# Toeplitz tiles read from two DRAM copies on the SP queue, and the input in four transfers instead of two

## The chip, the cores and the metric

One Trainium2 chip; the kernel runs on all 8 cores, each with its own quarter of the batch and half of the channels, and no core talks to another. The metric is the device time in microseconds (us) of the slowest core. Lower is better.

## The reference

```python
# x: (64, 32, 512) f32; ternary gate/up (1792, 512), down (512, 1792) with scales
W = weights[condition]; y = einsum('bct,bcd->bdt', x, W)         # per-batch channel mix
hidden = silu(y @ gate_w.T) * (y @ up_w.T)
x = x + hidden @ down_w.T
K = 2 * einsum('hn,hnl->hl', Ct, exp(dtA * arange(512))).real      # one 512-tap kernel per channel
u = (causal convolution of x with K, by FFT of length 1024) + x * D; u = u * mask
x = x + quantized(quantized(u) @ quantized(w).T)                   # fp8 values, 512 x 512
```

## The kernel before, in words

**Start.** The input of a core lies in the tile `x_in`, 128 partitions by 4 groups by 512 columns. SP's queue loads `ints`, then groups 0 and 1 in one transfer (L329, 512 KB), then `const`, then the zeros behind the padded kernel (L332). ScalarE's queue loads `cond_in`, groups 2 and 3 (L511), then `param` (L512). PE runs 61 warm-up matmuls (L998) and then `mix()` (L950): 16 matmuls for each group, and the first of a group waits for the transfer that holds it. The fourth group's matmuls finish the four column blocks one after the other. ScalarE copies them to `y_hi` (L517), and VectorE makes `y_lo` (L643). On VectorE, in program order, 16 small steps of an exponential on `param` (L664 to L690) stand ahead of `y_lo`. GpSimd (POOL) issues the feed-forward weights; the first of these transfers (L412) holds gate and up of block 0.

**Feed-forward.** There are 14 blocks j. For each, PE makes gate and up (L959, four groups of four matmuls), ScalarE the silu (L461), VectorE the product (L598), ScalarE its rounded part `h_hi` (L465) and POOL the rest `h_lo` (L352); two blocks later PE adds the down product (L973). VectorE computes the convolution kernel K and the rounding of w1 (L803 to L811) between its products, in an order written out by hand (`side_work`). POOL issues further loads after given blocks (`loads`).

**The convolution kernel.** K is split into two f16 parts (`k_parts`, 16 partitions) and written by SP (L334) to `conv_kernel_padded` in DRAM, laid out as part, group of four channels `hs`, 640 positions, 4 channels. A Toeplitz tile `toep[:, r, hs]` has 128 partitions of 4 KB, and partition p reads the 4 KB that begin p positions (8 bytes each) into the same region. POOL waits for the DRAM write and issues the two tiles of each `hs` after blocks 9, 10, 11 and 12 (L427), eight transfers of 512 KB.

**End.** `convolve(0)` on PE (L1026) uses hs 0 and 1, `convolve(last)` hs 2 and 3, each hs after a wait on its own semaphore. Then come the fp8 split, the last product (L1040), the joining (L1050), and the stores.

Of the kernel before, what the change touches and what calls it, by code (L numbers as in the profile page):

```python
# [12 lines left out]
F16 = mybir.dt.float16  # L13
# [10 lines left out]
P = 128  # L24
# [20 lines left out]
B, CH, T, COND, FF, N_STATE = 64 // BATCH_SPLIT, 32, 512, 16, 1792, 64  # L45
# [4 lines left out]
G = B // GB  # L50
# [3 lines left out]
L2 = 32  # L54
L1 = T // L2
KPAD = T + P
PARTS = 2
PART_PAIRS = [(0, 0), (0, 1), (1, 0)]
HS = 4
NHS = H // HS  # L60
MIX_COLS = GB * H
DOWN_LAG = 2
HBUFS = DOWN_LAG + 1
assert TILES == 2 and G == 2 * TILES and KT == 2 * TILES and G * H * COND == TILES * T and 2 * N_STATE == P and H * L2 == 512 and HS * KT * B * 2 == 512
# [15 lines left out]


def build_program(nc, x_mix, int_in, cond_w, weights, consts, params, late, w1, out):
    kpad = nc.dram_tensor("conv_kernel_padded", [PARTS, NHS, KPAD, HS], F16, kind="Internal")

    with ExitStack() as ctx:
        def sb(name, shape, dt=F32):
            return ctx.enter_context(nc.sbuf_tensor(name, shape, dt))
# [4 lines left out]
        def sem(name):  # L92
            return ctx.enter_context(nc.semaphore(name))
# [25 lines left out]
        x_in = sb("x_in", [P, G, T])  # L119
# [24 lines left out]
        toep = sb("toep", [P, PARTS, NHS, T, HS], F16)  # L144
# [36 lines left out]
        k_parts = sb("k_parts", [L1, PARTS, H * L2], F16)  # L181
        zero_k = sb("zero_k", [PARTS * NHS, P * HS], F16)
# [12 lines left out]
        s_int = sem("cond_and_length_loaded")  # L195
        s_cst = sem("const_loaded")
        s_cw = sem("cond_w_loaded")
        s_x = [sem(f"x_loaded{n}") for n in range(2)]
        s_par = sem("param_loaded")
        s_late = sem("residual_and_scales_loaded")  # L200
        s_w1l = sem("w1_loaded")
# [39 lines left out]
        s_kdr = sem("kernel_in_dram")  # L241
        s_toep = [sem(f"toeplitz_loaded{n}") for n in range(NHS)]
# [45 lines left out]
        def half_cols(n):  # L288
            return slice(n * T // 2, (n + 1) * T // 2)
# [19 lines left out]
        def groups_of(ps):  # L309

            return ps[:, :].rearrange("p (g n) -> p g n", g=G)[:, :, 0:MIX_COLS].rearrange("p g (q b) -> p g q b", b=GB)

# [13 lines left out]
        @block.sync  # L326
        def _(sp):
            sp.dma_start(ints[:, :], int_in).then_inc(s_int, 16)
            sp.dma_start(x_in[:, 0:G // 2, :].rearrange("p g t -> p (g t)"), x_mix[0, :, :]).then_inc(s_x[0], 16)  # L329
            sp.dma_start(const[:, :], consts).then_inc(s_cst, 16)  # L330
            sp.wait_ge(s_zk, 1)
            sp.dma_start(kpad[:, :, T:KPAD, :].rearrange("r g t i -> (r g) (t i)"), zero_k[:, :]).then_inc(s_kdr, 16)  # L332
            sp.wait_ge(s_ksb, 1)
            sp.dma_start(kpad[:, :, 0:T, :].rearrange("r g (a b) i -> a (r g) (b i)", b=L2),  # L334
                         k_parts[:, :, :].rearrange("p r (g n) -> p (r g) n", g=NHS)).then_inc(s_kdr, 16)
            for n in range(2):
                sp.wait_ge(s_fin[0][n], 1)
            sp.dma_start(out[:, 0, :], z[:, 0, :]).then_inc(s_out, 16)
            sp.wait_ge(s_fin[1][0], 1)
            sp.dma_start(out[:, 1, half_cols(0)], z[:, 1, half_cols(0)]).then_inc(s_out, 16)  # L340

            sp.wait_ge(s_out, 16 * 3)

        @block.gpsimd
        def _(pool):
            def load_weights(j):

                pool.dma_start(w_all[:, j, :, :], weights[j, :, :, :]).then_inc(s_w[j], 16)  # L348
# [55 lines left out]
            nc.gpsimd.memset(ones[:, :], 1.0).then_inc(s_one, 1)  # L404
            nc.gpsimd.memset(mix_w[:, :, MIX_COLS:], 0.0).then_inc(s_bd0, 1)
            nc.gpsimd.memset(zero_k[:, :], 0.0).then_inc(s_zk, 1)
# [13 lines left out]
            def load_late():  # L420
                pool.dma_start(late_in[:, :], late).then_inc(s_late, 16)

            def load_toeplitz(hs):
                pool.wait_ge(s_kdr, 32)
                for r in range(PARTS):
                    src = bass.AP(tensor=kpad, offset=(r * NHS + hs) * KPAD * HS, ap=[[HS, P], [1, T * HS]])
                    pool.dma_start(toep[:, r, hs, :, :].rearrange("p t i -> p (t i)"), src).then_inc(s_toep[hs], 16)  # L427

            ahead = [lambda j=j: load_weights(j) for j in range(LOADED_AHEAD, NJ)]
            loads = {0: (ahead[0],), 1: (load_w1,), 2: (ahead[1],), 3: (ahead[2],), 4: (ahead[3],), 5: (ahead[4],), 6: (ahead[5],),  # L430
                     7: (load_late,)}
            loads.update({9 + hs: (lambda hs=hs: load_toeplitz(hs),) for hs in range(NHS)})
            c_by_a()
            for j in range(NJ - 1):
                hidden_low(j)
# [18 lines left out]
        def _(act):  # L454
# [53 lines left out]
                A(abs_xr[:, tt, :], xr[:, tt, :], ACT.Abs, accum_out=x_sum[:, tt:tt + 1]).then_inc(s_xs, 1)  # L508

            act.dma_start(cond_in[:, :], cond_w).then_inc(s_cw, 16)  # L510
            act.dma_start(x_in[:, G // 2:, :].rearrange("p g t -> p (g t)"), x_mix[1, :, :]).then_inc(s_x[1], 16)  # L511
            act.dma_start(param[:, :], params).then_inc(s_par, 16)  # L512
            act.wait_ge(s_pi, 1)
            A(skip_abs[:, 0:1], half_pi[:, :], ACT.Silu)
            for k in range(KT):
# [63 lines left out]
        def _(dve):  # L579
# [21 lines left out]
            def mixing_weights():  # L601
# [17 lines left out]
                def blocks(g, summed):  # L619
                    dve.wait_ge(s_dve, summed)  # L620
                    V.tensor_tensor(
                        mix_w[:, g, 0:MIX_COLS].rearrange("p (q b) -> p q b", b=GB),
                        cond_sel[:, g, :].rearrange("p (q a) -> p q a", a=1).to_broadcast([P, H, GB]),
# [316 lines left out]
        def _(pe):  # L940
# [3 lines left out]
            def mix():  # L944

                for g in range(G):
                    pe.wait_ge(s_x[g // 2], 16)
                    pe.wait_ge(s_bd, g + 1)
                    for k in range(KT):
                        last = M(mix_banks[k][:, g * P:(g + 1) * P], x_in[:, g, k * P:(k + 1) * P], mix_w[:, g, :],  # L950
                                 start=True, stop=True)
                        if g == G - 1:
                            last.then_inc(s_mix, 1)
# [10 lines left out]
            def down_proj(tt, j):  # L964
                if j == 0:
                    pe.wait_ge(s_wd, 16)
                pe.wait_ge(s_hhi, j + 1)
                if j < NJ - 1:
                    pe.wait_ge(s_hlo, j + 1)
                else:  # L970
                    pe.wait_ge(s_hll, 1)
                for part, h in enumerate((h_hi, h_lo)):
                    last = M(acc[tt][:, :], h[:, j, tile_cols(tt)], down_w[:, j, :], start=(j == 0 and part == 0),  # L973
                             stop=(j == NJ - 1 and part == 1))
                if j == NJ - 1:
                    last.then_inc(s_acc, 1)
# [81 lines left out]
            for j in range(NJ):  # L1058
# [13 lines left out]
                if j in work_before:  # L1072
                    work_before[j]()
                if j >= DOWN_LAG:
                    down_proj(0, j - DOWN_LAG)
                if j in side_work:
                    side_work[j]()
            for j in range(DOWN_BETWEEN):
                down_proj(last, j)
            for j in range(NJ - DOWN_LAG, NJ):  # L1080
                down_proj(0, j)
# [101 lines left out]
```

## Time and profile before

| | us |
|---|---|
| median of 3 runs (lowest, highest) | 86.61 (85.4, 87.42) |
| the profiled execution's own time | 85.07 |
| its span on the slowest core, core 4 | 83.2 |
| PE, VectorE, ScalarE, POOL busy | 70.7, 58.3, 32.1, 35.4 |
| mean DMA rate over the span | 229 GB/s |

The span is the time from the first to the last instruction of a core. What lies around it is 1.87 us here. Times in the rows count from the start of the core's span. Where no core is named they are core 4's.

### The profile page before, as it was taken

The page shows a single profiled execution, that of the slowest core. Times are in us where ns is not written, and L with a number is a line of the kernel's source. Part 1 is how long each engine was busy: PE and PEld are TensorE (multiplying, and loading weights), DVE is VectorE, ACT ScalarE, POOL GpSimd, SP SyncE. Part 2 cuts the span into 40 slices and gives each one's busy share as a digit, 9 for nine tenths or more (in the row PEclk, how much of TensorE's full clock was granted, in tenths as well). Part 3 has the DMA queues.
Part 4 walks back from the last instruction along what each step waited for, and adds up shares of the span by engine and source line. Part 5 has one row for each costly group of instructions (what it writes and reads, how often), then busy time and mean ns, then how long its engine had stood idle before and what let it go on. Part 6 is the DMA issues. An engine that isn't in the chain of part 4 may idle for free.

```text
span 83.2 us, 1926 instructions; the slowest of 8 cores (81.1 to 83.2 us)
## 1 busy us (share of the span) xinstructions
PE 70.7 (85%) x715; PEld 63.1 (76%) x715; DVE 58.3 (70%) x190; ACT 32.1 (39%) x83; POOL 35.4 (43%) x69
## 2 busy tenths in 40 slices
PE   5994998997986889969999991998899999999820
PEld 5993996895865869869999991973777998988610
DVE  0495088489989449953988989864883969964770
ACT  0700032256303671348783360636223432448420
POOL 5299102038284975614630429699604106000000
PEclk9999999999999999999999999999999999999995
DMA  0969999999999999999999601999979930000033
GB/s 5 121 189 325 340 282 313 288 365 346 344 340 378 333 304 323 338 349 366 316 343 317 231 17 61 272 169 128 152 313 421 398 118 0 8 0 0 0 146 106
DMA packets 5065, 19.06 MB, mean 229 GB/s; under 512 B 1080, under 2 KB 1472, under 8 KB 4928
## 3 DMA queue, kind: packets, MB, share of 16 engines
q0 software_dynamic: 3600, 17.11, 66.7%
q1 hardware_dynamic: 880, 1.00, 5.2%
q10 hardware_dynamic: 576, 0.83, 3.5%
q8 instruction: 5, 0.08, 0.4%
q14 instruction: 4, 0.03, 0.1%
HBM read 18.38 MB, written 0.57 MB: 228 GB/s over the span
## 4 chain that ended last, share of the span: by engine, by line
DVE 40%; PE 27%; ACT 11%; DMA 10%; issue 7%; ACTq 1%; DVEq 0%
DMA param<-params 10%; PE acc L973 6%; DVE x_in L598 5%; DVE w_q L811 4%; PE ps_gate L1026 4%; PE ps_up L1026 4%; DVE w_raw L810 3%; PE acc L1040 3%; PE ps_misc L1040 3%; ACT w_exp L504 3%; DVE exp_poly L674 3%; PE ps_misc L991 2%; DVE w_raw L803 2%; DVE w_exp L804 2%; PE ps_gate L959 2%
## 5 line engine op out<-in xcount | busy, mean ns | idle before, releaser
L973 PE MATMUL acc<-ffn_weights 128*128 128x512 f32 x56 | 16.1, 407 | 4.1 <-POOL ffn_weights L352 3.7
L352 POOL TENSOR_TENSOR ffn_weights<-x_in,ffn_weights 128x256 fp32r<-128x256 f32 x13 | 11.4, 880 | 13.0 <-ACT ffn_weights L465 12.9
L973 PEld LDWEIGHTS acc<-ffn_weights 128*128 128x128 f32 x56 | 9.4, 188 | 6.9 <-issue 5.0
L465 ACT ACTIVATE ffn_weights<-x_in 128x256 fp32r<-128x256 f32 x14 | 5.8, 413 | 14.0 <-DVE x_in L598 14.0
L598 DVE SCALAR_TENSOR_TENSOR x_in<-ps_up,param,x_in 128x256 f32<-128x256 f32 x14 | 6.7, 479 | 6.3 <-ACT x_in L461 6.3
L959 PE MATMUL ps_gate<-y_lo,ffn_weights 128*128 128x256 f32 x56 | 9.6, 287 | 0.2 <-DVE y_lo L643 0.2
L959 PE MATMUL ps_up<-y_hi,ffn_weights 128*128 128x256 f32 x56 | 9.1, 285 | 0.7 <-DVE x_in L598 0.7
L959 PEld LDWEIGHTS ps_gate<-y_hi,ffn_weights 128*128 128x128 f32 x56 | 8.5, 188 | 1.2
L959 PE MATMUL ps_gate<-y_hi,ffn_weights 128*128 128x256 f32 x56 | 9.3, 287 | 0.0
L959 PE MATMUL ps_up<-y_lo,ffn_weights 128*128 128x256 f32 x56 | 8.8, 279 | 0.0
L959 PEld LDWEIGHTS ps_up<-y_hi,ffn_weights 128*128 128x128 f32 x56 | 7.5, 188 | 1.2 <-DVE x_in L598 0.9
L959 PEld LDWEIGHTS ps_gate<-y_lo,ffn_weights 128*128 128x128 f32 x56 | 7.7, 188 | 0.9 <-DVE y_lo L643 0.5
L998 PE MATMUL ps_gate<-ones 128*128 128x128 bf16 x73 | 7.0, 284 | 1.0 <-POOL ones L404 1.0
L959 PEld LDWEIGHTS ps_up<-y_lo,ffn_weights 128*128 128x128 f32 x56 | 7.5, 188 | 0.0
L998 PEld LDWEIGHTS ps_gate<-ones 128*128 128x128 bf16 x73 | 6.7, 135 | 1.0 <-POOL ones L404 1.0
L461 ACT ACTIVATE x_in<-ps_gate,param 128x256 f32<-128x256 f32 x14 | 6.4, 457 | 2.6 <-PE ps_gate L959 2.6
L348 POOL DMA_DIRECT2D ffn_weights<-weights x13 | 7.2, 577 | 0.0
L450 POOL TENSOR_TENSOR w_exp<-w_raw,x_in 128x512 f32<-128x512 f32 x2 | 2.6, 1292 | 7.9 <-ACT x_in L543 7.9
L427 POOL DMA_DIRECT2D toep<-conv_kernel_padded x8 | 4.4, 551 | 2.2 <-DMA conv_kernel_padded<-k_parts 2.2
L504 ACT ACTIVATE w_exp<-w_exp 128x512 f32<-128x512 f32 x4 | 2.5, 633 | 7.0 <-DVE w_exp L804 7.0
L811 DVE SCALAR_TENSOR_TENSOR w_q<-w_exp,w_raw 128x512 bf16<-128x512 f32 x4 | 4.5, 1135 | 0.1
L831 DVE TENSOR_SCALAR w_exp<-x_in 128x256 f32<-128x256 f32 x8 | 3.0, 372 | 2.3 <-ACT x_in L559 2.2
(177 smaller groups left out, 127.6 us busy)
## 6 DMA issues: line engine op xcount, KB each, us to landing
ffn_weights<-weights POOLq DMA_DIRECT2D x13, 768.0 KB, 11.8
toep<-conv_kernel_padded POOLq DMA_DIRECT2D x8, 512.0 KB, 9.8
w_raw<-w POOLq DMA_DIRECT2D x1, 1024.0 KB, 10.2
late_in<-late POOLq DMA_DIRECT2D x1, 832.0 KB, 8.5
x_in<-x_mix SPq DMA_DIRECT2D x1, 512.0 KB, 7.3
x_in<-x_mix ACTq DMA_DIRECT2D x1, 512.0 KB, 7.7
ffn_weights<-weights POOLq DMA_DIRECT2D x1, 512.0 KB, 7.6
ffn_weights<-weights POOLq DMA_DIRECT2D x1, 256.0 KB, 10.0
```

What stands on the lines that cost most here:

```text
L348: pool.dma_start(w_all[:, j, :, :], weights[j, :, :, :]).then_inc(s_w[j], 16)
L352: nc.gpsimd.tensor_tensor(h_lo[:, j, :], act_h[:, j % HBUFS, :], h_hi[:, j, :].bitcast(F32), ALU.subtract).then_inc(s_hlo, 1)
L461: A(act_h[:, j % HBUFS, :], pg[j % 2][:, 0:ROWS], ACT.Silu, scale=gate_sc[:, j:j + 1]).then_inc(s_silu, 1)
L465: A(h_hi[:, j, :], act_h[:, j % HBUFS, :], ACT.Copy).then_inc(s_hhi, 1)
L504: A(w1_exp[:, m, :], w1_exp[:, m, :], ACT.Copy, scale=ROUND_E4M3).then_inc(s_wr, 1)
L598: V.scalar_tensor_tensor(act_h[:, j % HBUFS, :], pu[j % 2][:, 0:ROWS], up_sc[:, j:j + 1], act_h[:, j % HBUFS, :], ALU.mult, ALU.mult).then ...
L811: V.scalar_tensor_tensor(w1_q[:, m, :], e, FP8_MIN_NORMAL * ROUND_E4M3, w, ALU.max, ALU.subtract).then_inc(s_wq, 1)
L959: last = M(ps[:, 0:ROWS], w[:, j, k, :], (y_hi, y_lo)[part][:, k, :], start=(part == 0 and k == 0), stop=(part == 1 and k == KT - 1))
L973: last = M(acc[tt][:, :], h[:, j, tile_cols(tt)], down_w[:, j, :], start=(j == 0 and part == 0), stop=(j == NJ - 1 and part == 1))
L998: M(ps[:, 0:P], ones[:, :], ones[:, :], start=True, stop=True)
L1026: last = M(ps[:, hn, d:KT, :], toep[:, kp, hs, T - (d + 1) * P:T - d * P, hn], u[:, part, h, 0:KT - d, :], start=(d == 0 and (kp, part) == ...
L1040: last = M(last_banks[tt][n][:, 0:T // 2], q[:, c, tile_cols(tt)], w1_q[:, c, half_cols(n)], start=(i == 0 and c == 0), stop=(i == len(par ...
```

## The change

The padded kernel stands in DRAM twice, the second copy 46 KB behind the first (40 KB of data and a gap of 3072 f16 elements). SP writes both copies and both tails of zeros. Each Toeplitz transfer reads partitions 0 to 63 from the first copy and 64 to 127 from the second: its source has the dimensions 2 (copies) by 64 (partitions) by 2048 elements, its destination 128 partitions by 2048. All eight are issued by SP, one after the other, as soon as both copies are written, and no longer by POOL. The input is loaded by four transfers of 256 KB, groups 0 and 2 on SP's queue and 1 and 3 on ScalarE's, `param` goes ahead of groups 1 and 3, and `mix()` waits for each group alone. `x_mix` in DRAM is now one block for each group, so a row is 2 KB and not 4 KB.

```diff
@@ -59,6 +59,7 @@
 HS = 4
 NHS = H // HS
 MIX_COLS = GB * H
+COPIES, COPY_GAP = 2, 3072
 DOWN_LAG = 2
 HBUFS = DOWN_LAG + 1
 assert TILES == 2 and G == 2 * TILES and KT == 2 * TILES and G * H * COND == TILES * T and 2 * N_STATE == P and H * L2 == 512 and HS * KT * B * 2 == 512
@@ -80,7 +81,7 @@
 
 
 def build_program(nc, x_mix, int_in, cond_w, weights, consts, params, late, w1, out):
-    kpad = nc.dram_tensor("conv_kernel_padded", [PARTS, NHS, KPAD, HS], F16, kind="Internal")
+    kpad = nc.dram_tensor("conv_kernel_padded", [COPIES, PARTS * NHS * KPAD * HS + COPY_GAP], F16, kind="Internal")
 
     with ExitStack() as ctx:
         def sb(name, shape, dt=F32):
@@ -195,7 +196,7 @@
         s_int = sem("cond_and_length_loaded")
         s_cst = sem("const_loaded")
         s_cw = sem("cond_w_loaded")
-        s_x = [sem(f"x_loaded{n}") for n in range(2)]
+        s_x = [sem(f"x_loaded{n}") for n in range(G)]
         s_par = sem("param_loaded")
         s_late = sem("residual_and_scales_loaded")
         s_w1l = sem("w1_loaded")
@@ -326,13 +327,24 @@
         @block.sync
         def _(sp):
             sp.dma_start(ints[:, :], int_in).then_inc(s_int, 16)
-            sp.dma_start(x_in[:, 0:G // 2, :].rearrange("p g t -> p (g t)"), x_mix[0, :, :]).then_inc(s_x[0], 16)
+            for g in range(0, G, 2):
+                sp.dma_start(x_in[:, g, :], x_mix[g, :, :]).then_inc(s_x[g], 16)
             sp.dma_start(const[:, :], consts).then_inc(s_cst, 16)
             sp.wait_ge(s_zk, 1)
-            sp.dma_start(kpad[:, :, T:KPAD, :].rearrange("r g t i -> (r g) (t i)"), zero_k[:, :]).then_inc(s_kdr, 16)
+            padded = [kpad[n, 0:PARTS * NHS * KPAD * HS].rearrange("(r g t i) -> r g t i", r=PARTS, g=NHS, i=HS) for n in range(COPIES)]
+            for n in range(COPIES):
+                sp.dma_start(padded[n][:, :, T:KPAD, :].rearrange("r g t i -> (r g) (t i)"), zero_k[:, :]).then_inc(s_kdr, 16)
             sp.wait_ge(s_ksb, 1)
-            sp.dma_start(kpad[:, :, 0:T, :].rearrange("r g (a b) i -> a (r g) (b i)", b=L2),
-                         k_parts[:, :, :].rearrange("p r (g n) -> p (r g) n", g=NHS)).then_inc(s_kdr, 16)
+            for n in range(COPIES):
+                sp.dma_start(padded[n][:, :, 0:T, :].rearrange("r g (a b) i -> a (r g) (b i)", b=L2),
+                             k_parts[:, :, :].rearrange("p r (g n) -> p (r g) n", g=NHS)).then_inc(s_kdr, 16)
+            sp.wait_ge(s_kdr, 32 * COPIES)
+            own = P // COPIES
+            for hs in range(NHS):
+                for r in range(PARTS):
+                    src = bass.AP(tensor=kpad, offset=(r * NHS + hs) * KPAD * HS,
+                                  ap=[[PARTS * NHS * KPAD * HS + COPY_GAP + own * HS, COPIES], [HS, own], [1, T * HS]])
+                    sp.dma_start(toep[:, r, hs, :, :].rearrange("p t i -> p (t i)"), src).then_inc(s_toep[hs], 16)
             for n in range(2):
                 sp.wait_ge(s_fin[0][n], 1)
             sp.dma_start(out[:, 0, :], z[:, 0, :]).then_inc(s_out, 16)
@@ -420,16 +432,9 @@
             def load_late():
                 pool.dma_start(late_in[:, :], late).then_inc(s_late, 16)
 
-            def load_toeplitz(hs):
-                pool.wait_ge(s_kdr, 32)
-                for r in range(PARTS):
-                    src = bass.AP(tensor=kpad, offset=(r * NHS + hs) * KPAD * HS, ap=[[HS, P], [1, T * HS]])
-                    pool.dma_start(toep[:, r, hs, :, :].rearrange("p t i -> p (t i)"), src).then_inc(s_toep[hs], 16)
-
             ahead = [lambda j=j: load_weights(j) for j in range(LOADED_AHEAD, NJ)]
             loads = {0: (ahead[0],), 1: (load_w1,), 2: (ahead[1],), 3: (ahead[2],), 4: (ahead[3],), 5: (ahead[4],), 6: (ahead[5],),
                      7: (load_late,)}
-            loads.update({9 + hs: (lambda hs=hs: load_toeplitz(hs),) for hs in range(NHS)})
             c_by_a()
             for j in range(NJ - 1):
                 hidden_low(j)
@@ -508,8 +513,9 @@
                 A(abs_xr[:, tt, :], xr[:, tt, :], ACT.Abs, accum_out=x_sum[:, tt:tt + 1]).then_inc(s_xs, 1)
 
             act.dma_start(cond_in[:, :], cond_w).then_inc(s_cw, 16)
-            act.dma_start(x_in[:, G // 2:, :].rearrange("p g t -> p (g t)"), x_mix[1, :, :]).then_inc(s_x[1], 16)
             act.dma_start(param[:, :], params).then_inc(s_par, 16)
+            for g in range(1, G, 2):
+                act.dma_start(x_in[:, g, :], x_mix[g, :, :]).then_inc(s_x[g], 16)
             act.wait_ge(s_pi, 1)
             A(skip_abs[:, 0:1], half_pi[:, :], ACT.Silu)
             for k in range(KT):
@@ -944,7 +950,7 @@
             def mix():
 
                 for g in range(G):
-                    pe.wait_ge(s_x[g // 2], 16)
+                    pe.wait_ge(s_x[g], 16)
                     pe.wait_ge(s_bd, g + 1)
                     for k in range(KT):
                         last = M(mix_banks[k][:, g * P:(g + 1) * P], x_in[:, g, k * P:(k + 1) * P], mix_w[:, g, :],
@@ -1155,7 +1161,7 @@
                  "scale": rep(scale)}
         ints = {"cond": cond, "cond_no": rep(np.arange(COND, dtype=cond.dtype)), "length": rep(a["itok_B_78_3631"][bs])}
         arrays = {
-            "x_mix": x.reshape(2, G // 2, P, T).transpose(0, 2, 1, 3).reshape(2, P, G // 2 * T),
+            "x_mix": x.reshape(G, P, T),
             "int_in": np.concatenate([ints[n] for n in INT_COLS], axis=1),
             "cond_w": np.concatenate([np.tile(a["L0_cond_weights"][:, order][:, :, hs].transpose(1, 2, 0).reshape(CH, H * COND), (GB, 1)),
                                       own_batch], axis=1),
```

## Rows read from the trace of the kernel before

**Rows 1.** Head of the page, and the shares of the chain that ended last.
```profile
span 83.2 us, 1926 instructions; the slowest of 8 cores (81.1 to 83.2 us)
...
DVE 40%; PE 27%; ACT 11%; DMA 10%; issue 7%; ACTq 1%; DVEq 0%
```

**Rows 2.** Timeline, 0 to 17 us: start, duration, engine, line, operation [idle before].
```profile
1.00 6.13 PE L998 MATMUL ps_gate<-ones 128*128 128x128 bf16 x61 [1.00 <-POOL ones L404]
...
3.70 0.71 POOL L412 DMA_DIRECT2D ffn_weights<-weights  x1 [1.99 <-DMA cond_in<-cond_w]
...
8.50 0.71 PE L950 MATMUL acc<-mix_w,x_in 128*128 128x128 f32 x4 [1.37 <-DMA x_in<-x_mix]
...
10.23 0.17 DVE L664 TENSOR_SCALAR rate<-param 128x16 f32<-128x16 f32 x1 [2.72 <-DMA param<-params]
...
12.23 1.13 PE L959 MATMUL ps_gate<-y_hi,ffn_weights 128*128 128x256 f32 x4
...
13.60 0.76 DVE L643 TENSOR_TENSOR y_lo<-acc,y_hi 128x256 fp32r<-128x256 f32 x2
...
15.30 0.63 PE L959 MATMUL ps_up<-y_lo,ffn_weights 128*128 128x256 f32 x4
```

**Rows 3.** DMA queues of the page: packets, MB, share of 16 engines.
```profile
q1 hardware_dynamic: 880, 1.00, 5.2%
q10 hardware_dynamic: 576, 0.83, 3.5%
```

**Rows 4.** Timeline of SP's queue: the two writes to the padded kernel.
```profile
2.13 0.37 SPq L332 DMA_DIRECT2D conv_kernel_padded<-zero_k  x1
41.03 0.33 SPq L334 DMA_DIRECT2D conv_kernel_padded<-k_parts  x1
```

**Rows 5.** Timeline of POOL, 46 to 60 us: the first and the last Toeplitz issues.
```profile
49.32 1.09 POOL L427 DMA_DIRECT2D toep<-conv_kernel_padded  x2 [2.18 <-DMA conv_kernel_padded<-k_parts]
...
57.20 1.11 POOL L427 DMA_DIRECT2D toep<-conv_kernel_padded  x2
```

**Rows 6.** DMA issues of the whole span: KB each, median us to landing.
```profile
toep<-conv_kernel_padded POOLq DMA_DIRECT2D x8, 512.0 KB, 9.8
...
ints<-int_in SPq DMA_DIRECT2D x1, 18.0 KB, 2.5
```

**Rows 7.** DMA issue at 57.75 us and that before it, the last Toeplitz pair.
```profile
toep<-conv_kernel_padded POOLq DMA_DIRECT2D x2, 512.0 KB, 9.8
```

**Rows 8.** Windows: start:end, us, PE, PEld, DVE, ACT, POOL busy, PEclk, DMA share, GB/s.
```profile
54.00:61.00 7.00, 6.20 (x27) 4.45 (x26) 4.75 (x10) 3.34 (x11) 5.59 (x9) 1.00 0.98 145
61.00:66.00 5.00, 5.00 (x71) 4.25 (x71) 3.35 (x12) 1.74 (x7) 1.29 (x1) 1.00 1.02 419
...
70.80:83.20 12.40, 8.44 (x112) 7.18 (x109) 7.38 (x27) 4.71 (x11) 0.00 (x0) 0.93 0.12 44
```

**Rows 9.** Timeline of PE, 62 to 84 us: the two halves of the convolution.
```profile
64.23 3.37 PE L1026 MATMUL ps_up<-u,toep 128*128 128x64 f16 x96
...
69.13 3.36 PE L1026 MATMUL ps_gate<-u,toep 128*128 128x64 f16 x96 [0.15 <-DVE u L896]
```

**Rows 10.** DMA issues between 3.6 and 4.4 us: core 4, then core 7.
```profile
ffn_weights<-weights POOLq DMA_DIRECT2D x1, 512.0 KB, 7.6
...
ffn_weights<-weights POOLq DMA_DIRECT2D x1, 512.0 KB, 8.3
```

**Rows 11.** Timeline of VectorE, 47 to 53 us: one step of two successive blocks.
```profile
47.61 0.41 DVE L803 TENSOR_SCALAR w_raw<-w_raw 128x512 f32<-128x512 f32 x1
...
51.04 0.94 DVE L803 TENSOR_SCALAR w_raw<-w_raw 128x512 f32<-128x512 f32 x1
```

**Rows 12.** Spans and clocks of all cores: the second slowest.
```profile
core 7: 82.7 us, clock 0.979
```

## The prediction, before the result was known

> **What bounds the kernel now.** I read the page's head and its chain first [rows 1]. VectorE has 40% of that chain and PE 27%; DMA has 10%, and all of that is one wait at the start. So DMA matters in two places only: where the input and `param` arrive, and where it could yet become late, the Toeplitz tiles.
>
> The start is the timeline of 0 to 17 us [rows 2]. PE's warm-up ends at 7.13 and mix() begins at 8.50, after 1.37 us of waiting for the input. VectorE begins the exponential at 10.23, after 2.72 us of waiting for `param`, and reaches `y_lo` at 13.60, though the first of mix's results must have been in `y_hi` by 12.23, when PE reads it. Block 0 of the feed-forward ends at 15.93 (15.30 + 0.63). From there VectorE's program order carries the lateness on.
>
> The Toeplitz tiles are the second place. POOL waits for the DRAM write until 49.32 and issues two tiles, then two more after each of three blocks, the last pair from 57.20 on [rows 5]. The last lands near 57.75 + 9.8 = 67.6 [rows 7]. The second half of convolve(last), which needs it, starts near 70.8 (69.13 and half of 3.36) [rows 9]. So there are about 3 us to spare, and nothing waits now. The 4.19 MB take the time from about 51 to 67.6, 250 GB/s on the mean; within it the engines are full at 145 GB/s for 7 us and full at 419 GB/s for 5 us [rows 8]. The slow stretch is what a second copy could help.
>
> **The change, part by part.**
>
> *The split of a Toeplitz transfer over the DMA engines* decides most. SP's queue q1 shows 880 packets, ScalarE's q10 576 [rows 3]. Each 128-row transfer should be 128 data packets and one completion packet for each of 16 engines, 144 in all. ScalarE has four transfers of 128 rows: 4 x 144 = 576, exact. SP has seven: six of 128 rows or runs (`ints`, the input, `const`, the kernel's 16 x 8 runs, two stores) make 864, and 16 are left for the zeros, whose outermost dimension is 8: 8 data and 8 completion packets. Had those rows been spread over 16 engines the total would be 888. So a queue of this kind divides a transfer along the outermost dimension, among as many engines as that dimension can feed. In the new Toeplitz transfers the source's outermost dimension is 2, the copies, and the destination's is 128, the partitions. One split must serve both sides, and the only common one here is 2 (or none): engine 0 would take copy 0 and partitions 0 to 63, engine 1 the rest. No row shows a transfer whose two sides differ, so this is inferred.
>
> By the Trainium skill (DMA: Bandwidth & Descriptors, section "Why a DMA increments its semaphore by 16 and not by 1") a transfer goes to the largest number of engines, up to 16, that divides the outermost dimension of both access patterns, which is 2 here. The trace agrees where it can, with 8 completion packets for an outermost dimension of 8 [rows 3].
>
> *The price on two engines.* Full engines move 419 GB/s, 26.2 each [rows 8]; two move 52.4, and 4.19 MB take 80.0 us. The start: the kernel's write is issued at 41.03 [rows 4] and releases POOL at 49.32, 8.3 us later. With a start that is 2 us earlier (below) and twice the runs the release comes between 47.3 and 51; I take 48.5, since the 8.3 us are mostly the queue of weight loads ahead, whose bytes stay. The fixed part from issue to landing is 2.5 us, that of the 18 KB `ints` [rows 6]. So the last tile lands at 48.5 + 2.5 + 80.0 = 131.0. Everything that could hide it is then done: hs 0 lands near 71, hs 1 near 91, hs 2 near 111. Behind the last tile stand the last quarter of the convolution, the product, the joining and the stores, 12.4 us from 70.8 to 83.2 with 8.44 us of PE [rows 8]. PE will have been idle for nearly 20 us by then; today its granted clock is 0.93 over this stretch, with the fall where PE goes idle at the end. At the lower of its two levels (1.2 against 2.4 GHz) all of its work would cost 8.4 us more, at the upper nothing. I take 3. Span 131.0 + 12.4 + 3 = 146.4; with the 1.9 around it 148.3 on the scale of the profiled execution (85.07), which lies 1.5 below the median. That difference belongs to the stretches that now hide behind the transfer, so I add none of it: **148**. Ends: 144 (release at 47.3, no clock loss) and 156 (release at 51, the whole clock loss). A rate of 145 / 16 = 9 GB/s an engine would make it far longer; I leave that out, since it belongs to 16 engines crowding on one 5 KB region.
>
> *Taken off POOL:* eight issues of about 0.55 us and the 2.18 us wait [rows 5]. Behind them stood `h_lo` of block 10, which PE's down product needs, but VectorE's rounding chain ends later, so this gains nothing directly. VectorE's L803 takes 0.94 us in that stretch against 0.41 a block earlier [rows 11]; up to 0.5 us comes back on core 4, bounds 0 and 0.6.
>
> *Moved to SP:* eight issues of some 0.4 us. Nothing waits behind them but the stores, at the end.
>
> *The input in pieces, `param` ahead.* Group 0 should be there when the warm-up ends, and mix() can start at 7.13, 1.37 earlier, if each next group lands before the last is multiplied (0.9 us each). `param`'s wait goes: the 16 steps take 3.4 us (10.23 to 13.60), so `y_lo` could start near 10.9. What is late next is the first weight transfer, issued at 3.70 and landing 7.6 later, at 11.3 [rows 2, 10]. From there block 0 needs four times 0.47, and ends near 13.2, 2.7 earlier than now. Rows of 2 KB double the packets of the input: 0 to 0.6 us more before the weights. So core 4 gains 2.1 to 2.7 there. On core 7 the weights land at 3.77 + 8.3 = 12.1 [rows 10], and the gain is only 1.3 to 1.6, while it is the second slowest at 82.7 [rows 12].
>
> **The rivals.**
>
> *All sixteen engines work (a finer split exists).* For it: the eight completion packets show only a case where both sides have the same outermost size. Then the tiles start at about 49, need 10 to 17 us, and are in time. The start decides: core 7 goes from 82.7 to about 81.2, core 4 to 80.4; the slowest falls 2.0, from 83.2 to 81.2, and from the median 86.6 to **84.6** (83.3 to 86).
>
> *Sixteen engines, and the start gains little.* Smaller rows or a late group 3 hold the weights and mix() back by as much as the split gives: 0 to 1 us gained, **86.0**.
>
> *Sixteen engines, but the crowded rate holds for all eight tiles,* since SP now issues them together. At 145 GB/s they take 28.9 us and end at 48.5 + 2.5 + 28.9 = 79.9; with 12.4 and 1.9 that is **94**. It decides from the point where the last tile lands after 68.8 (70.8 less 2), a mean rate under 235 GB/s from 51 on; now it is 250. The second copy speaks against it.
>
> **How the numbers follow.** Two engines 0.52 (148), sixteen with a gain 0.28 (84.6), sixteen with little 0.14 (86.0), crowded 0.06 (94). The first is likeliest because the packet counts support it, and is held at half because no row has two sides that differ. The two-engine case alone has the range 144 to 156, but holds too little of the chance; to leave out no more than 2 in 10 the range must reach to the others: 84 to 156. Slower by over 2%, about what a measurement of this kernel can tell from no change: 0.52 + 0.06 and 0.01 from the middle, 0.59. Faster by over 2% (under 84.9): most of the second case, 0.21. Within: 0.20.
>
> **What the profile after would show.** Two engines: over the Toeplitz loads a DMA share near 0.13 at some 52 GB/s, SP's transfers landing 10 us apart, PE waiting at L1026 for `toep` three or four times for about 20 us, and on q1 two completion packets for each of the eight. Sixteen: a share near 1, rates over 250 GB/s, no wait at L1026. The start: VectorE at L664 near 7.5, mix() at 7.1, PE's first L959 waiting for weights until 11.3 to 12.1. I am wrong if the split follows the destination's 128 alone, or if the two sides' dimensions are brought to one shape before the transfer is issued.

## The result, and the profile after

The changed kernel takes **149.72 us** in the median of 4 runs (149.34 to 150.31), the kernel before 87.02 (4 runs, 85.40 to 87.59). The ratio is 1.741, with a 95% interval of 1.718 to 1.765. In some executions of any of these kernels the cores of one die are granted a lower clock and take some per cent longer; a ratio here holds the other executions against each other, which are called undisturbed below. The profiled run took 150.31, its span is 147.1 (core 7), and the other cores have 144.9 to 146.6.

First the page of the changed kernel: head, the rows of DMA busy share and of GB/s in 40 slices (3.68 us each), two queues, and the chain that ended last.

```profile
span 147.1 us, 1930 instructions; the slowest of 8 cores (144.9 to 147.1 us)
...
DMA  6899999999997011111111111111111111110003
GB/s 130 188 311 320 320 313 353 341 339 340 338 342 260 5 55 51 47 56 52 52 56 53 51 52 52 51 53 51 52 52 56 53 51 52 52 49 0 0 7 136
...
q1 hardware_dynamic: 2224, 5.24, 10.2%
q10 hardware_dynamic: 720, 0.83, 2.0%
...
DMA 41%; SPq 30%; DVE 12%; PE 9%; ACT 3%; issue 3%; DVEq 0%; ACTq 0%
```

The chain was 40% VectorE and 10% DMA [rows 1]. Now 71% of it is DMA and SP's DMA queue. For 22 slices the engines are busy to a tenth, at some 52 GB/s: two of sixteen. The packets of q1 say the same. Of the 2224, what is not Toeplitz is 1184: the 880 of before [rows 3], plus 144 for a second transfer of x, 144 + 16 for the second copy's two writes, by the same count as in the prediction. The other 1040 are 8 x (128 + 2): two completion packets a transfer. ScalarE's q10 has 144 more, also one more transfer.

Next PE's timeline, the four parts of the convolution and the first product behind them.

```profile
72.59 2.04 PE L1032 MATMUL ps_up<-u,toep 128*128 128x64 f16 x48 [11.16 <-DMA toep<-conv_kernel_padded]
...
92.61 2.07 PE L1032 MATMUL ps_up<-u,toep 128*128 128x64 f16 x48 [17.98 <-DMA toep<-conv_kernel_padded]
112.81 2.04 PE L1032 MATMUL ps_gate<-u,toep 128*128 128x64 f16 x48 [15.67 <-DMA toep<-conv_kernel_padded]
132.82 2.07 PE L1032 MATMUL ps_gate<-u,toep 128*128 128x64 f16 x48 [17.96 <-DMA toep<-conv_kernel_padded]
134.74 1.01 PE L1046 MATMUL acc<-w_q,q_coarse 128*128 128x256 bf16 x4
...
137.95 0.60 PE L1046 MATMUL ps_misc<-w_q,q_fine_small 128*128 128x256 bf16 x4
```

Before, the two halves were 96 matmuls each without a wait [rows 9]. Now each part waits for its pair of tiles, 20.0 to 20.2 us after the last. The first product takes 1.01 us for four matmuls against 0.60 later: the lower clock, until about 137.8.

The windows show it by stage (start:end, us, PE, PEld, DVE, ACT, POOL busy, granted clock, DMA share, GB/s), as [rows 8] did before.

```profile
70.00:128.00 58.00, 8.62 (x162) 8.25 (x162) 4.87 (x14) 2.29 (x6) 1.26 (x1) 0.53 0.13 53
128.00:133.00 5.00, 0.18 (x4) 0.19 (x5) 0.00 (x0) 0.00 (x0) 0.00 (x0) 0.50 0.10 43
133.00:147.10 14.10, 10.09 (x108) 8.07 (x106) 5.77 (x20) 3.86 (x9) 0.00 (x0) 0.83 0.10 37
```

The view of SP's issues: duration in ns (least, median, most), first and last start.

```profile
L347 SPq DMA_DIRECT2D toep<-conv_kernel_padded x8: 562/9000/16864, 49.0 to 92.7; - x8
```

The queue itself was held up: the shortest issue takes 0.56 us, the longest 16.9, the last begins at 92.7. I had not expected that.

The start on core 7, to be held against [rows 2]:

```profile
1.00 5.30 PE L1004 MATMUL ps_gate<-ones 128*128 128x128 bf16 x61 [1.00 <-POOL ones L416]
6.14 0.66 PE L956 MATMUL acc<-mix_w,x_in 128*128 128x128 f32 x4
...
8.21 0.71 PE L956 MATMUL acc<-mix_w,x_in 128*128 128x128 f32 x4 [0.96 <-DMA x_in<-x_mix]
...
11.40 0.77 PE L965 MATMUL ps_gate<-y_hi,ffn_weights 128*128 128x256 f32 x4 [0.24 <-DMA ffn_weights<-weights]
```

A group is eight matmuls in the trace, two such lines, and not the 16 named above. Group 0 no longer waits, group 1 does. VectorE begins the exponential at 7.60 instead of 10.01 (core 7 of the kernel before), and block 0 ends at 13.58 instead of 15.73. This part of the change works, and can't be seen in the time.

### The profile page after: what moved, and what is told of

It is laid out like the page before. It is cut to its first block, busy times and chain, and to the rows that moved or that the text cites. A ratio compares the mean times of both kernels' runs of the same rounds, so it can differ in the third digit from the quotient of the medians.

```text
span 147.1 us, 1930 instructions; the slowest of 8 cores (144.9 to 147.1 us)
## 1 busy us (share of the span) xinstructions
PE 72.8 (50%) x715; PEld 64.9 (44%) x715; DVE 57.5 (39%) x190; ACT 32.3 (22%) x83; POOL 30.7 (21%) x61
## 3 DMA queue, kind: packets, MB, share of 16 engines
q1 hardware_dynamic: 2224, 5.24, 10.2%
## 4 chain that ended last, share of the span: by engine, by line
DMA 41%; SPq 30%; DVE 12%; PE 9%; ACT 3%; issue 3%; DVEq 0%; ACTq 0%
SPq L347 30%; DMA toep<-conv_kernel_padded 27%; DMA conv_kernel_padded<-k_parts 7%; DMA ffn_weights<-weights 5%; PE acc L1046 3%; DMA cond_in<-cond_w 2%; PE ps_misc L1046 2%; DVE x_in L604 2%; PE ps_gate L1032 1%; PE ps_misc L997 1%; PE ps_gate L965 1%; DVE k_parts L792 1%; ACT k_all L498 1%; DVE exp_poly L680 1%; ACT x_in L466 1%
## 5 line engine op out<-in xcount | busy, mean ns | idle before, releaser
L1032 PE MATMUL ps_gate<-u,toep 128*128 128x64 f16 (+3 forms) x96 | 4.1, 207 | 33.6 <-DMA toep<-conv_kernel_padded 33.6
L1032 PEld LDWEIGHTS ps_gate<-u,toep 128*128 128x128 f16 x96 | 4.0, 121 | 33.9 <-DMA toep<-conv_kernel_padded 18.1
L1032 PE MATMUL ps_up<-u,toep 128*128 128x64 f16 (+3 forms) x96 | 4.1, 206 | 29.1 <-DMA toep<-conv_kernel_padded 29.1
L1032 PEld LDWEIGHTS ps_up<-u,toep 128*128 128x128 f16 x96 | 4.0, 120 | 29.6 <-DMA toep<-conv_kernel_padded 18.1
L844 DVE TENSOR_TENSOR x_in<-ps_gate,w_exp 128x256 f32<-128x256 f32 x2 | 0.8, 425 | 34.8 <-PE ps_gate L1032 34.8
L561 ACT ACTIVATE q_coarse_small<-w_exp 128x256 fp8e4<-128x256 f32 x4 | 1.7, 416 | 38.2 <-DVEq L919 38.2
L965 PE MATMUL ps_gate<-y_lo,ffn_weights 128*128 128x256 f32 x56 | 8.8, 279 | 0.0
L902 DVE TENSOR_TENSOR u<-acc,u 128x256 f16<-128x256 f32 x1 | 0.4, 424 | 20.5 <-ACT u L545 20.5
```

What stands on the lines that cost most here:

```text
L561: A(q_halves(q_coarse_small, tt)[n], halves(low, tt)[n], ACT.Copy, scale=-1.0, saturate=False).then_inc(s_qcs, 1)
L965: last = M(ps[:, 0:ROWS], w[:, j, k, :], (y_hi, y_lo)[part][:, k, :], start=(part == 0 and k == 0), stop=(part == 1 and k == KT - 1))
L1032: last = M(ps[:, hn, d:KT, :], toep[:, kp, hs, T - (d + 1) * P:T - d * P, hn], u[:, part, h, 0:KT - d, :], start=(d == 0 and (kp, part) == ...
```

## The experiments

Twelve kernels ran, in three groups of four; each group has its own runs of the kernel before (medians 87.63, 88.01 and 87.78 us). The convolution matmuls are L1032 in all that keep the new input (L1028 in e5, L1026 before and in e6).

### First group: which engines, and does anything stay?

**e1_alternate.** Both copies, but the even partitions read copy 0 and the odd ones copy 1, so that the outermost dimension of the source is 64.

```
-  ap=[[copy stride + own * HS, COPIES], [HS, own], [1, T * HS]]
+  ap=[[COPIES * HS, own], [copy stride + HS, COPIES], [1, T * HS]]
```

> The changed kernel with one thing different: even partitions read copy 0 and odd ones copy 1, so that the source's dimensions are 64 by 2 by 2048 and no longer 2 by 64 by 2048. Copies, bytes, queue and input stay. Theory (the outermost dimension of 2 confines a transfer to two engines): the largest number up to 16 that fits 64 and 128 is 16, the DMA share goes from 0.13 to about 1, the last tile lands before 69, and the time is 84.6 (83.3 to 86). Rival 1 (SP's queue carries these transfers at 52 GB/s whatever their shape): unchanged at 149.7. Rival 2 (two distant copies are what is slow): unchanged too.

**e2_one_copy.** The changed kernel with `COPIES = 1`: tiles on SP's queue and the new input stay.

```
-COPIES, COPY_GAP = 2, 3072
+COPIES, COPY_GAP = 1, 3072
```

> The changed kernel with one copy (the source's outermost dimension is then 128). Theory: 16 engines, about 85; against the kernel with alternating copies it tells what the second copy is worth: if crowding on one region sets the rate, the mean rate here is near 250 GB/s or below and the last tile may land up to 10 us later than there, with the time 85 to 94. Rival 1 (SP's queue is slow): 149.7. Rival 2 (the distant copies are slow): about 85 as well, so this run alone doesn't part it from the theory; the one with alternating copies does.

**e3_four_copies.** `COPIES = 4`, a quarter of the partitions from each.

```
-COPIES, COPY_GAP = 2, 3072
+COPIES, COPY_GAP = 4, 3072
```

> The changed kernel with four copies, 32 partitions each: the source's outermost dimension is 4. Theory: four engines at 26.2 GB/s each, 105 GB/s and a DMA share of 0.25; 4.19 MB take 40 us instead of 80, the last wait at the convolution ends near 94 instead of 132.8 (two more writes cost 0 to 2 us ahead), and the time is about 111. Rival 1 and 2 (queue, or distance of copies): 149.7 or above. A third, that a transfer over several copies loses by each further copy: slower than 150.

**e4_pool_halves.** The changed kernel, with the same source halves issued from POOL's queue after blocks 9 to 12, as before.

```
-  sp.dma_start(toep[:, r, hs], src)     # on SP, all eight together
+  pool.dma_start(toep[:, r, hs], src)   # in load_toeplitz(hs), after block 9 + hs
```

> The changed kernel with its eight transfers of the 2 by 64 shape issued by POOL after blocks 9 to 12, as in the kernel before, all else as changed. If the rule of the outermost dimension belongs to SP's and ScalarE's queues alone, POOL's queue spreads them over 16 engines: about 85, a DMA share near 1. If it holds for POOL's queue and always on the same two engines: about 150. If it holds but each transfer gets another pair of engines, several run side by side: a DMA share between 0.13 and 1, each transfer landing about 10 us or more after its issue, and a time of 85 to 95.

**Measured.** e1: 87.39 us (10 runs), ratio 0.996 (0.991 to 1.002). e2: 86.14 (4 runs), 0.984 (0.968 to 1.001). e3: 112.77, one run. e4: 94.82, one run. First e3's page, its head, GB/s in 40 slices (2.77 us each) and q1; then e4's head, its packets by size and its row of POOL's queue:

```profile
span 110.9 us, 1934 instructions; the slowest of 8 cores (108.4 to 110.9 us)
...
GB/s 53 127 242 379 279 328 336 336 335 339 341 329 350 308 341 348 294 134 3 55 92 99 105 102 106 103 103 105 105 103 105 111 103 102 28 0 0 0 95 95
...
q1 hardware_dynamic: 2560, 5.32, 14.4%
```

```profile
span 93.0 us, 1930 instructions; the slowest of 8 cores (89.5 to 93.0 us)
...
DMA packets 12682, 19.15 MB, mean 206 GB/s; under 512 B 8432, under 2 KB 8832, under 8 KB 12544
...
q0 software_dynamic: 10768, 17.14, 66.6%
```

**What follows.** The mechanism is shown from three sides. The same two copies with 64 outermost take the time from 149.7 to 87.4; four outermost give some 104 GB/s (99 to 111 by slice), which is four engines' rate, and 112.8 us; and the packets follow (q1 of e3: 8 x (128 + 4) Toeplitz packets in 2560; of e1: 8 x 144 in 2336). On SP's queue the number of engines is set by the outermost dimension that both sides can share, and what the second copy is for has no part in it. On POOL's queue the same access pattern costs less. e4's q0 has 8320 packets for the tiles, 8 x 1040, where the kernel before has 8 x 144. The rows were not cut: 1024 packets carry 4 KB each, as before. The 7168 more, 896 a transfer, carry 4 bytes each (the page of the kernel before has 1080 packets under 512 B, e4's 8432); what they are for no run shows. The tiles land 18.3 us after their issue instead of 9.8 [rows 6], and most of the stretch runs at 210 to 245 GB/s. How many engines each of its transfers used was not told apart; time and landing are as the third case of its expectation has them.

But e1 and e2 start as early as the changed kernel and are barely faster than before. The timeline of PE on e2's slowest core, 7, and then on core 3:

```profile
61.38 3.37 PE L1032 MATMUL ps_up<-u,toep 128*128 128x64 f16 x96
...
66.28 0.84 PE L1032 MATMUL ps_gate<-u,toep 128*128 128x64 f16 x20 [0.15 <-DVE u L902]
69.61 2.90 PE L1032 MATMUL ps_gate<-u,toep 128*128 128x32 f16 x76 [2.49 <-issue]
72.36 1.01 PE L1046 MATMUL acc<-w_q,q_coarse 128*128 128x256 bf16 x4
```

```profile
61.74 3.37 PE L1032 MATMUL ps_up<-u,toep 128*128 128x64 f16 x96
...
66.64 3.36 PE L1032 MATMUL ps_gate<-u,toep 128*128 128x64 f16 x96 [0.15 <-DVE u L902]
69.86 0.60 PE L1046 MATMUL acc<-w_q,q_coarse 128*128 128x256 bf16 x4
```

PE stops for 2.49 us after exactly 20 products. Seven cores of e1 and four of e2 stop like this, always at the same product, and "issue" means that nothing the profile shows was awaited. It isn't the tiles: the 21st product reads the same hs 2 as the first 20. What the timeline doesn't show, the queues do. q8 carries PE's instructions in packets of 16 KB. Queues of e1's core 3, windows 67.0 to 67.5 and 67.5 to 68.0:

```profile
q1 hardware_dynamic: 51, 0.20, 97.6%
q14 instruction: 1, 0.01, 3.9%
...
q1 hardware_dynamic: 29, 0.07, 35.1%
q8 instruction: 1, 0.02, 11.7%
```

The instruction packet moves just as the Toeplitz packets run out. From the packet records of e2 (us; "ready" is the start of ps_gate plus 20 products of 0.035):

```
core                      0      1      2      3      4      5      6      7
last Toeplitz packet  67.72  66.62  68.28  65.55  66.45  64.44  66.43  68.73
q8 packet has landed  66.80  65.36  66.86  65.44  66.77  65.10  65.04  68.31
PE ready for the 21st 67.38  66.96  67.03  67.34  67.52  67.13  67.06  66.98
PE goes on            68.19      -  68.26      -  68.05      -      -  69.61
```

Over the profiles of e1, e2, e5, e6 (of which the last two are below) 20 cores stop, all after 20 products, and PE goes on 1.28 to 1.59 us after the landing. These 20 were ready at most 1.03 us after it. Of the other 28 cores, with those of the kernel before and of e7, two were ready 1.22 and 1.19 us after it (e1's core 4, e5's core 5), and their next product begins 0.32 and 0.20 us after the 20th instead of 0.035, again 1.48 and 1.35 us after the landing. The other 26 were ready at least 1.33 us after it, and none stops. When nothing crowds, the packet starts 1.08 us after ps_up's first matmul (the changed kernel: 72.59 and 73.67); on e2's core 7 it is 5.98 us.

A long stop costs more than its own length. On e1's core 3 PE stands for 1.67 us, and from 72.4 on its granted clock is 0.50 for 3.4 us, after which it is 1.00 again:

```profile
69.83 2.67 PE L1032 MATMUL ps_gate<-u,toep 128*128 128x32 f16 x76 [1.67 <-issue]
72.36 1.01 PE L1046 MATMUL acc<-w_q,q_coarse 128*128 128x256 bf16 x4
...
76.21 0.60 PE L1046 MATMUL ps_misc<-w_q,q_coarse_small 128*128 128x256 bf16 x4
```

At half the clock 3.4 us do the work of 1.7, so the stop costs some 3.4 us in all (an estimate): this core has 84.9 us, and the same core of e11 below, without a stop, 81.1. The same fall, 3.4 us long and beginning at 69.8 to 72.4, stands behind six of the seven stops of 1.49 us or more in e1, e2 and e5 (not on e1's core 0), and behind none of the shorter ones.

So I formed a new theory, F in the expectations below, against S, that the Toeplitz traffic on SP's queue does the harm. F says: the earlier start carries PE ahead of its own instructions, which queue behind the Toeplitz packets. (ps_up is convolve(0) and ps_gate convolve(last); where the expectations say that the last convolution begins, or 1.1 us into it, ps_up is meant.)

### Second group: whose gain, and whose stop?

**e5_input_only.**

```
-  sp:  x[0:2];   act: x[2:4], param
+  sp:  x[0], x[2];   act: param, x[1], x[3]       # on the kernel before
```

> The kernel before with the input part alone: x in eight transfers alternating between SP's and ACT's queue, param ahead of ACT's, one kpad, Toeplitz tiles still on POOL's queue. Two theories of why e1 and e2 gained so little. F (fetch): the earlier start carries PE 1 to 2 us earlier into the last convolution, but the packet with PE's next instructions (16 KB, queue q8) stands behind Toeplitz packets on its DMA engine; PE stops after 20 products of ps_gate until that packet has landed plus some 1.4 us. By F block 0 ends near 13.6 to 14.5 us, the first product of the last convolution comes 1 to 1.5 us sooner than before, the stop shows on half of the cores or more, and the median is 86.0 to 87.0 (ratio 0.985 to 1.00). S (the Toeplitz traffic on SP's queue does the harm): there is no stop here, since the tiles are on POOL's queue, and the median is 85.0 to 85.6 (ratio 0.975 to 0.98).

**e6_param_ahead.**

```
-  act.dma_start(x_in[:, G // 2:], x_mix[1]);  act.dma_start(param, params)
+  act.dma_start(param, params);  act.dma_start(x_in[:, G // 2:], x_mix[1])
```

> The kernel before with one swap: param ahead of ACT's half of x. If param (and with it the mixing weights) set the start, block 0 ends 1 to 2 us sooner (13.6 to 14.5) as with the whole input part, and the time goes as in e5. If the four pieces of x on each queue set it, block 0 ends where it did (14.7 to 15.9) or later, as groups 4 to 7 of x now come behind param, and the median stays at 86.5 to 87.5.

**e7_sp_queue_only.**

```
-  pool: toep[:, r, hs] <- kpad, after blocks 9 to 12
+  sp:   toep[:, r, hs] <- kpad, all eight behind the write of kpad
```

> The kernel before with the queue part alone: one kpad, old input, the eight Toeplitz issues on SP's queue right behind its write of kpad. F: nothing at the start changes, the tiles land at most 1 to 2 us sooner, PE does not reach the 20th product of ps_gate before its instructions are there, no stop on most cores, median 86.2 to 87.2 (ratio 0.99 to 1.00). S: the stop shows although the start is the old one, and the median is 87.5 to 88.5 (ratio 1.005 to 1.015).

**e8_waits_in_blocks.**

```
 for j in range(NJ):
+    for _ in range(13):
+        pe.wait_ge(s_one, 1)
```

> The one-copy version e2 with 85 more instructions on PE's queue: waits for a semaphore that has been met since the start, spread over the 14 blocks. They compute nothing; they move the places at which PE's instruction stream is fetched, so that the packet that was asked for 1.1 us into the last convolution is asked for some 85 instructions earlier, 4 to 5 us sooner. F: the packet (q8, 64 to 67.5 us in e2) starts near 58 to 62, no core stops after 20 products of ps_gate, and the slowest core of e2 (84.1 us) falls to about 81.7: median 84.0 to 85.2, ratio to the kernel before 0.965 to 0.98, unless the extra instructions themselves cost more than 1 us in the blocks. If the stop has another cause (the Toeplitz packets slow PE itself, or ps_gate's data are late), it stays at the same product and the median stays at 86.1 or is a little above.

**Measured.** e5 87.18 us (5 runs), e7 88.40 (4 runs), against 88.01 for the kernel before; of each only one run was undisturbed, 87.18 and 86.09, so no ratio stands. By the median alone e7 would lie where S puts it (87.5 to 88.5), by its undisturbed run just under where F does (86.2 to 87.2). Their traces are the evidence. **e6: 85.07, ratio 0.970 (0.961 to 0.978). e8: 83.60 (83.29 to 84.32), ratio 0.958 (0.948 to 0.967).** (The input has four pieces in all, two on each queue; my expectations of e5, e6 and e12 speak of eight, or of four on each, which is wrong.) PE on e5's core 1, the slowest:

```profile
67.64 0.84 PE L1028 MATMUL ps_gate<-u,toep 128*128 128x64 f16 x20 [0.15 <-DVE u L898]
69.97 3.11 PE L1028 MATMUL ps_gate<-u,toep 128*128 128x32 f16 x76 [1.49 <-issue]
```

e7's core 3, then the slowest core of e8, 0:

```profile
64.62 3.37 PE L1024 MATMUL ps_up<-u,toep 128*128 128x64 f16 x96
...
69.53 3.36 PE L1024 MATMUL ps_gate<-u,toep 128*128 128x64 f16 x96 [0.15 <-DVE u L894]
```

```profile
62.44 3.37 PE L1032 MATMUL ps_up<-u,toep 128*128 128x64 f16 x96
...
67.35 3.37 PE L1032 MATMUL ps_gate<-u,toep 128*128 128x64 f16 x96 [0.15 <-DVE u L902]
70.57 0.60 PE L1046 MATMUL acc<-w_q,q_coarse 128*128 128x256 bf16 x4
```

**What follows.** e5 has the early start and the tiles on POOL's queue, and six of its cores stop. e7 has the old start and the tiles on SP's queue, and none does. So the stop comes with the early start, not with SP's queue: S fell, F stands. In e8 the packet starts at 60.5 to 61.7 on seven cores, no core stops, and in the profiled run no core is over 81.5. Its time is a little below the 84.0 to 85.2 that I expected. The extra instructions (13 waits in each of 14 blocks, of which the page counts 85 instructions more, 2013 against 1928) cost nothing that shows: in e8 the first matmul of ps_up comes at 61.5 to 62.5, in e2 on cores 3 and 7 at 61.7 and 61.4. e6 gains nearly all of the start by one swap. Block 0's last group begins at 12.64 to 14.38 (in e5 12.86 to 13.96, before 13.60 to 15.30); its time is the lower one also because three of its cores stop, for at most 0.66 us, against six of e5, for up to 1.49.

### Third group: the parts put together

**e9_param_and_waits** is e6 with e8's waits, **e10_waits_only** the kernel before with them, **e11_alternate_and_waits** is e1 with them, and **e12_sp_param_waits** e7 with e6's swap and the waits. Each adds to its base the lines

```
+    for _ in range(13):
+        pe.wait_ge(s_one, 1)
```

> The kernel before with two changes: param ahead of ACT's half of x (e6, ratio 0.970) and the 85 extra instructions on PE's queue (e8). F: in e6 three of eight cores still stopped, by 0.4 to 0.9 us; with the fetch moved earlier none does, and the gain is the start's alone and whole: median 83.3 to 84.5, ratio 0.95 to 0.965. If the extra instructions helped e8 in another way that is tied to SP's queue, the ratio stays at 0.97.

> The kernel before with the 85 extra instructions alone. F: its profiled cores show no stop, as PE comes 1 to 2 us later to that place, so moving the fetch gives nothing or up to 1 us in runs in which the packet is late: ratio 0.99 to 1.00. A rival, that the extra instructions help in themselves (they space PE's work and keep the clock), gives 0.97 to 0.98 here.

> The two-copy kernel with the copies taken by even and odd partitions (e1, 16 engines, ratio 0.996) and the 85 extra instructions. F: the stops of 0.4 to 2 us on seven of its eight cores go, and what remains against e8 is the cost of the second copy's writes, 0 to 1 us later tiles: median 83.5 to 85.0, ratio 0.955 to 0.975. If reading two copies itself is what cost e1 its gain, the ratio stays near 0.99.

> One copy, tiles on SP's queue (e7), x in its two old halves with param ahead of ACT's (e6), and the 85 extra instructions. It differs from e8 by x in two pieces instead of eight, and from e9 by the tiles' queue. F: as e9 within 0.5 us, 83.3 to 84.5, ratio 0.95 to 0.965, since neither the queue nor the number of pieces is on the path once param is ahead and the fetch is early. If the eight pieces of x carried the start, block 0 ends 0.5 us or more later than in e8 (13.6).

**Measured** (4 runs each): e9 84.19 (83.90 to 84.49), e10 86.31 (85.80 to 86.88), e11 83.64 (83.03 to 84.08), e12 83.73 (83.49 to 83.82); the kernel before 87.78, and 86.12 and 87.34 in the two of its runs that were undisturbed, too few for a ratio with an interval. The kernels are held against each other instead. Head of e11's page:

```profile
span 81.2 us, 2015 instructions; the slowest of 8 cores (80.8 to 81.2 us)
```

**What follows.** With the fetch early the start is worth 2.1 us (e10 to e9). A part of this may be PE's clock: in the profiles of e7 and e10, which have the old start, six of 16 cores fall to 0.50 at 8.5 to 9.8 us, behind PE's wait for the input, for 3.4 us or, on e10's core 7, for 6.8; in those of e6, e9 and e12, with `param` ahead, none of 24 does, but neither does any of the eight of the kernel before. How much of the gain it makes stays open. The waits alone are worth at most 1 us or so: 86.31 lies between the two undisturbed runs of before, whose mean is 86.73. So they act through the early start, not in themselves, and the rival of e10 (0.97 to 0.98) is not borne out, as far as two runs can tell (86.31 to 86.73 is 0.995). e10 also shows the fetch at its new place (after 93 products of ps_up, which is 23 before the old one, 96 + 20), on the one core where it is late there. PE on core 5:

```profile
63.78 3.27 PE L1026 MATMUL ps_up<-u,toep 128*128 128x64 f16 x93
67.84 0.27 PE L1026 MATMUL ps_up<-u,toep 128*128 128x16 f16 x3 [0.79 <-issue]
```

The packet had landed at 66.27 there, 1.57 us before PE goes on.

e1, with two copies, went from 87.39 to 83.64 by the same waits: its reads were never what held it. And e11, e12 and e8 (83.60, in another group) can't be told apart: neither the second copy, nor SP's queue, nor four pieces of x against two are worth anything measurable. (The four pieces make the cores more alike: block 0's last group begins at 13.20 to 13.82 in e8 and at 12.62 to 14.68 in e12.) What is late next shows on e11's core 7, which waits 0.40 us for the tiles of hs 3 at 68.60.

The best versions take 83.6 to 83.7 us, over 3 us less than the kernel before. Of what the change is named for only e11 has the second copy, and it gives nothing there.

## Why the prediction was right, and where it was off

**The split: right, and now shown.** I had inferred from 8 completion packets that 2 outermost on one side limit the transfer to two engines. e1, e3 and the count of 1040 bear it out. The rule of the Trainium skill that I had named beside it (DMA: Bandwidth & Descriptors, "Why a DMA increments its semaphore by 16 and not by 1") gives 2, 4 and 16 engines for the three shapes, and the traces agree: 52 and some 104 GB/s, and for the third a DMA share of 0.93 at 311 GB/s (e1, core 3, 57 to 62 us).

**The rate: right.** 52.4 GB/s was computed, 53 measured over 70 to 128 us; the pairs are 20.0 to 20.2 us apart, where 80.0 / 4 was expected.

**The release: 48.5 against 48.99** (first issue). It lay inside my bounds.

**The last tile: 131.0 against 132.4** (last packet of core 7). 0.5 us is the release; the rest lies in the fixed part and the pairs' 20.1 instead of 20.0. PE's last part then begins at 132.82.

**The tail: the clock term was mis-sized.** I had 12.4 + 3 = 15.4. From 132.82 to the end are 14.3, so 1.9 for the clock. The lower clock holds only until 137.8, about 5 us after PE has work again, and four matmuls cost 1.01 to 1.06 instead of 0.60 there. In sum the span was forecast at 146.4 and came to 147.1; the two misses nearly cancel. 148.0 was forecast and 149.72 measured. (The stated range of 84 to 156 held the rivals' times as well; it is the 148, the two completion packets and the waits for `toep` that speak for the mechanism.) The profiled run has 3.2 us around its span, where I had added 1.9.

**The start: right in size on core 4, too small on core 7, and one step wrong.** Block 0 was to end near 13.2, a gain of 2.1 to 2.7 on core 4 and 1.3 to 1.6 on core 7. It ends at 13.59 on core 4, 2.3 earlier, and at 13.58 on core 7, 2.15 earlier: PE has the weights there by 11.40, and not at 12.1. VectorE began at 7.60 (7.5 forecast). But mix() doesn't begin at 7.13: the warm-up ends sooner on this core (6.30), and then group 1, behind `param` on ScalarE's queue, is late at 8.21. I had required each next group to land in time and not priced that it doesn't.

**"Eight issues of some 0.4 us": wrong.** They take 60.6 us in sum in the changed kernel, 27.1 in e3, 5.5 in e1. "Nothing waits behind them but the stores" was right, so it cost nothing.

**The rival of sixteen engines: its reasons failed.** It was never tested by the change itself, but e1 and e2 are that case: 84.6 forecast, 87.4 and 86.1 measured. (The second rival, sixteen engines and little gained at the start, had 86.0, but its reason isn't the one: the start was gained.) I gave the whole gain of the start to the end, with the argument that VectorE's order carries it on. It does, to 62 us; then PE outruns its instructions, and behind the longest stops the clock falls too. The question "what is late next" I had asked at the start alone. With the fetch moved, e11 has 83.6, so the estimate of the gain itself held. The crowded rate (94) didn't come: e1's last Toeplitz packets end at 66.9 to 68.9, although SP issued them together. Nor did the second copy speed them: from the first Toeplitz packet to the last pass 16.5 to 17.9 us on e1's cores, with one copy 15.2 to 17.8 in the kernel before and 16.3 to 20.5 in e2.

## What to carry to other kernels

Before a DMA is cut into a few large parts for locality, look at the outermost dimension of both access patterns: put the large count outermost (64 x 2 instead of 2 x 64), or the transfer runs on two engines. A gain made early in a kernel is only worth something if nothing later is tied to a time of its own, as the end of a block of transfers; when a gain disappears, look for a stop "issue" in a run of like matmuls and at the instruction packets, and compare the cores that stop with those that don't. Measure each part of a bundled change alone: here one swap of two lines (e6) carried the gain and one access pattern the whole loss.

## What the runs showed of the hardware

- **Instruction fetch shares the DMA engines.** A packet of 16 KB for PE, some 0.93 us long, started up to 4.9 us later than where nothing crowds (5.98 us behind ps_up's first matmul instead of 1.08), behind Toeplitz packets, and PE went on 1.28 to 1.59 us after it had landed (20 stops). 85 idle instructions upstream moved the fetch to a place where it is rarely late (one of the 40 profiled cores of e8 to e12), and took 87.4 us to 83.6 (e1 to e11).
- **An engine's DMA queue is held up by slow transfers.** With two engines a 512 KB issue took up to 16.9 us on SP's queue, with four up to 5.6, with sixteen 0.58 to 0.73 (the slowest core of each run).
- **POOL's queue treats the 2 x 64 source otherwise:** 1040 packets a transfer instead of 130 on SP's, 128 of 4 KB and 912 of 4 bytes, and 94.8 us instead of 149.7.
- **PE's clock:** 0.50 to 0.53 granted over 63 us in which PE worked for 8.8; it came back at 137.8, 5 us into the tail, not at once. Behind a stop of 1.67 us it fell to 0.50 for 3.4 us (e1's core 3), which cost about as much again as the stop.
